# Transposing u instead of silu(u) in a 30-step scan, with a second silu on the transposed tile and new order tables

### Which function is being tuned?

```python
def step(h, _):                              # lax.scan, N_ITERS = 30
    h = h + 0.01 * jnp.tanh(h)
    h = h * jax.nn.sigmoid(h)                # silu
    h = _layernorm(h, ln_w, ln_b)            # over 128 features, eps 1e-5
    h = jnp.einsum('bsc,dc->bsd', h, W) + b
    return (h, None)

x = x + gnn(_layernorm(x), adj)              # 4 relations: masks @ x @ weight[r], summed, + bias
x = x + scan(step, _layernorm(x), 30)        # x: (16, 512, 128) f32
```

### What was edited?

The transpose now reads u rather than v = silu(u). ACT no longer copies the transposed tile as it is: it applies silu to it on the way from PSUM to SBUF (`silu_T`). The row-wise silu stays, since the statistics are taken from v, so silu is applied twice in each step. The order tables of all four engines are new: DVE takes the var of chunks 0 and 1 (before: of chunk 3), POOL that of chunks 2 and 3. The add at the end of the scan moves from the scale entry into one more round of the u entry.

```diff
--- before.py
+++ after.py
@@ -23,19 +23,20 @@
 
 ORDER = {
     "act": (
-        ("silu", 3, 2), ("copy", 2, 2), ("silu", 0, 1), ("copy", 3, 2), ("tanh", 1, 1), ("copy", 0, 1),
-        ("tanh", 2, 1), ("silu", 1, 1), ("tanh", 3, 1), ("silu", 2, 1), ("copy", 1, 1), ("tanh", 0, 0),
+        ("silu_T", 0, 1), ("silu", 3, 2), ("tanh", 1, 1), ("silu_T", 3, 2), ("tanh", 2, 1), ("silu", 1, 1),
+        ("silu_T", 1, 1), ("silu", 2, 1), ("tanh", 0, 0), ("silu_T", 2, 1), ("tanh", 3, 1), ("silu", 0, 0),
     ),
     "dve": (
-        ("u", 2, 1), ("scale", 0, 1), ("stats", 1, 1), ("u", 3, 1), ("stats", 2, 1), ("u", 0, 0), ("stats", 3, 1),
-        ("scale", 1, 1), ("var", 3, 1), ("stats", 0, 0), ("scale", 2, 1), ("u", 1, 0), ("scale", 3, 1),
+        ("stats", 0, 1), ("var", 0, 1), ("scale", 2, 2), ("stats", 3, 2), ("u", 1, 1), ("scale", 0, 1),
+        ("u", 2, 1), ("stats", 1, 1), ("var", 1, 1), ("scale", 3, 2), ("stats", 2, 1), ("u", 0, 0),
+        ("scale", 1, 1), ("u", 3, 1),
     ),
     "pe": (
-        ("bias", 2, 3), ("product", 0, 2), ("bias", 3, 3), ("turn", 1, 2), ("bias", 0, 2), ("turn", 2, 2),
-        ("product", 1, 2), ("turn", 3, 2), ("product", 2, 2), ("bias", 1, 2), ("turn", 0, 1), ("product", 3, 2),
+        ("turn", 3, 2), ("product", 0, 1), ("bias", 2, 2), ("product", 3, 2), ("turn", 1, 1), ("turn", 2, 1),
+        ("bias", 0, 1), ("product", 1, 1), ("bias", 3, 2), ("turn", 0, 0), ("product", 2, 1), ("bias", 1, 1),
     ),
     "pool": (
-        ("var", 2, 2), ("rstd", 2, 2), ("rstd", 3, 2), ("var", 0, 1), ("rstd", 0, 1), ("var", 1, 1), ("rstd", 1, 1),
+        ("var", 3, 2), ("rstd", 3, 2), ("rstd", 1, 1), ("var", 2, 1), ("rstd", 2, 1), ("rstd", 0, 0),
     ),
 }
 
@@ -124,7 +125,7 @@
             return psum[:, i, 0:tiles * D].rearrange("p (j d) -> p j d", d=D)
 
         h_ps = [bank(4 * (c // CPB) + c % CPB, TPC) for c in range(C)]
-        vT_ps = [bank(4 * (c // CPB) + CPB + c % CPB, TPC) for c in range(C)]
+        uT_ps = [bank(4 * (c // CPB) + CPB + c % CPB, TPC) for c in range(C)]
         hT_ps = [psum[:, 4 + r, :] for r in range(R)]
         y_ps = [bank(2 + c, TPC) for c in range(C)]
         warm_ps = bank(7, T)
@@ -171,7 +172,7 @@
         s_stats = sems("s_stats", C)
         s_var = sems("s_var", C)
         s_rstd = sems("s_rstd", C)
-        s_vT_ps = sems("s_vT_ps", C)
+        s_uT = sems("s_uT", C)
         s_vT = sems("s_vT", C)
         s_product = sems("s_product", C)
         s_scaled = sems("s_scaled", C)
@@ -189,10 +190,10 @@
         def run_scan(engine, stages, first=()):
 
 
-            for n in range(N_ITERS + MOST_STEPS_BEHIND):
+            for n in range(N_ITERS + 1 + MOST_STEPS_BEHIND):
                 for name, c, behind in ORDER[engine]:
                     step = n - behind
-                    if 0 <= step < N_ITERS and not (step == 0 and c < CPB and name in first):
+                    if 0 <= step < N_ITERS + (name == "u") and not (step == 0 and c < CPB and name in first):
                         stages[name](c, step)
 
         block = ctx.enter_context(nc.Block())
@@ -363,10 +364,10 @@
 
             def step_turn(c, step):
 
-                pe.wait_ge(s_v[c], step + 1)
+                pe.wait_ge(s_u[c], step + 1)
                 for t in range(TPC):
-                    last = nc.tensor.transpose(vT_ps[c][:, t, :], v[:, c, t, :], ident[:, :])
-                last.then_inc(s_vT_ps[c], 1)
+                    last = nc.tensor.transpose(uT_ps[c][:, t, :], u[:, c, t, :], ident[:, :])
+                last.then_inc(s_uT[c], 1)
 
             def step_product(c, step):
 
@@ -418,10 +419,10 @@
                 act.wait_ge(s_u[c], step + 1)
                 nc.scalar.activation(v[:, c], u[:, c], ACT.Silu).then_inc(s_v[c], 1)
 
-            def step_copy(c, step):
-
-                act.wait_ge(s_vT_ps[c], step + 1)
-                nc.scalar.activation(vT[:, c], vT_ps[c], ACT.Identity).then_inc(s_vT[c], 1)
+            def step_silu_T(c, step):
+
+                act.wait_ge(s_uT[c], step + 1)
+                nc.scalar.activation(vT[:, c], uT_ps[c], ACT.Silu).then_inc(s_vT[c], 1)
 
             for c in range(CPB):
                 step_tanh(c, 0)
@@ -429,7 +430,7 @@
                 step_silu(c, 0)
             for r in range(R):
                 copy_h(1, r)
-            run_scan("act", {"tanh": step_tanh, "copy": step_copy, "silu": step_silu}, first=("tanh", "silu"))
+            run_scan("act", {"tanh": step_tanh, "silu_T": step_silu_T, "silu": step_silu}, first=("tanh", "silu"))
 
         @block.vector
         def _(dve):
@@ -536,6 +537,12 @@
 
             def step_u(c, step):
 
+                if step == N_ITERS:
+
+                    dve.wait_ge(s_h[c], N_ITERS)
+                    nc.vector.tensor_tensor(chunk_of(x1, c), h_ps[c], chunk_of(x1, c), ALU.add)\
+                        .then_inc(s_sum[c], 1)
+                    return
                 dve.wait_ge(s_tanh[c], step + 1)
                 nc.vector.scalar_tensor_tensor(out=u[:, c], in0=tanh_out[:, c], scalar=TANH_SHARE,
                                                in1=h0[:, c] if step == 0 else h_ps[c],
@@ -552,11 +559,6 @@
                 dve.wait_ge(s_rstd[c], step + 1)
                 nc.vector.tensor_tensor(h_ps[c], h_ps[c], over_features(rstd[:, c]), ALU.mult)\
                     .then_inc(s_scaled[c], 1)
-                if step == N_ITERS - 1:
-
-                    dve.wait_ge(s_h[c], N_ITERS)
-                    nc.vector.tensor_tensor(chunk_of(x1, c), h_ps[c], chunk_of(x1, c), ALU.add)\
-                        .then_inc(s_sum[c], 1)
 
             def step_var(c, step):
```

### Where does the old version spend its time?

How to read it: one execution, slowest core, us unless ns; L and a number is a source line. 1 busy time by engine, 2 the same in 40 slices (tenths; PEclk the granted TensorE clock), 3 DMA queues, 4 the chain that set the end, 5 groups by cost and what they waited for, 6 DMA issues and landing times.

```text
span 181.5 us, 3226 instructions; the slowest of 8 cores (179.2 to 181.5 us)
## 1 busy us (share of the span) xinstructions
PE 159.1 (88%) x982; PEld 113.1 (62%) x982; DVE 154.2 (85%) x462; ACT 124.6 (69%) x370; POOL 116.5 (64%) x234
## 2 busy tenths in 40 slices
PE   7259999969999999999999999999999999999961
PEld 2023674847776666766676666666777777776640
DVE  2189985387999999999999999999999999999973
ACT  3000416266888888888888888888888888888840
POOL 4404595134777777777777777777777777777741
PEclk9956999996999999999999999999999999999998
DMA  4891000000000000000000000000000000000012
GB/s 61 99 257 31 0 2 4 0 0 0 7 0 0 0 0 5 0 0 0 4 0 2 2 0 4 0 0 0 0 5 2 0 2 4 0 0 0 0 34 87
DMA packets 2564, 2.77 MB, mean 15 GB/s; under 512 B 497, under 2 KB 1906, under 8 KB 2546
## 3 DMA queue, kind: packets, MB, share of 16 engines
q0 software_dynamic: 576, 1.05, 4.6%
q1 hardware_dynamic: 1970, 1.51, 2.6%
HBM read 3.08 MB, written 0.52 MB: 20 GB/s over the span
## 4 chain that ended last, share of the span: by engine, by line
PE 65%; DVE 17%; ACT 7%; DMA 5%; issue 4%; POOL 0%; POOLq 0%
PE psum L377 25%; PE psum L368 14%; PE psum L386 12%; PE psum L320 9%; DVE psum L553 8%; DVE u L540 6%; ACT tanh_out L414 6%; DMA adjT<-adj_t 5%; PE psum L333 4%; DVE stats L444 1%; DVE x L558 1%; ACT v L419 0%; POOL rstd L250 0%; DVE h L497 0%; DVE xn L462 0%
## 5 line engine op out<-in xcount | busy, mean ns | idle before, releaser
L290 POOL TENSOR_TENSOR rstd<-var,minus_half 128x2 f32<-128x2 f32 x120 | 83.4, 703 | 8.3 <-DVE var L564 0.8
L377 PE MATMUL psum<-w,vT 128*128 128x128 f32 x480 | 82.0, 294 | 0.5 <-ACT vT L424 0.5
L377 PEld LDWEIGHTS psum<-w,vT 128*128 128x128 f32 x480 | 63.8, 193 | 5.3 <-ACT vT L424 0.9
L414 ACT ACTIVATE tanh_out<-psum 128x256 f32<-128x256 f32 x116 | 44.5, 383 | 19.8 <-PE psum L386 19.2
L553 DVE TENSOR_TENSOR psum<-psum,rstd 128x256 f32<-128x256 f32 x120 | 51.1, 426 | 4.4 <-PE psum L377 0.6
L368 PE MATMUL psum<-ident,v 128*128 128x128 f32 x240 | 50.2, 291 | 4.8 <-ACT v L419 1.1
L444 DVE BATCH_NORM_STATS2 stats<-v 128x6 f32<-128x256 f32 x120 | 50.9, 424 | 0.3
L540 DVE SCALAR_TENSOR_TENSOR u<-tanh_out,psum 128x256 f32<-128x256 f32 x116 | 47.5, 409 | 4.1 <-ACT tanh_out L414 0.4
L419 ACT ACTIVATE v<-u 128x256 f32<-128x256 f32 x120 | 49.5, 412 | 1.7 <-DVE u L540 1.7
L424 ACT ACTIVATE vT<-psum 128x256 f32<-128x256 f32 x120 | 44.7, 372 | 3.5 <-PE psum L368 3.4
L286 POOL TENSOR_SCALAR var<-stats 128x2 f32<-128x2 f32 x90 | 19.6, 218 | 34.1 <-DVE stats L444 34.1
(11 more groups left out here) (41 smaller groups left out, 52.1 us busy)
## 6 DMA issues: line engine op xcount, KB each, us to landing
adjT<-adj_t POOLq DMA_DIRECT2D x4, 256.0 KB, 8.5
x<-x SPq DMA_DIRECT2D x4, 128.0 KB, 5.1
out<-x SPq DMA_DIRECT2D x4, 128.0 KB, 1.9
wg<-gnn_weight SPq DMA_DIRECT2D x1, 256.0 KB, 7.7
ident<-units SPq DMA_DIRECT2D x1, 64.0 KB, 8.2
wT<-ffn_w SPq DMA_DIRECT2D x1, 64.0 KB
gnn_bias_rows<-gnn_bias SPq DMA_DIRECT2D x1, 64.0 KB, 5.5
bias<-part SPq DMA_DIRECT2D x3, 0.2 KB, 1.7
```

The source lines that it names most:

```text
L290: nc.gpsimd.tensor_tensor(rstd[:, c], var[:, c], minus_half[:, 0:TPC], ALU.pow)\
L377: last = nc.tensor.matmul(h_ps[c][:, t, :], vT[:, c, t, :], w2[:, :], start=(t == 0), stop=(t == TPC - 1))
L414: nc.scalar.activation(tanh_out[:, c], src, ACT.Tanh).then_inc(s_tanh[c], 1)
```

### What were the times without the change?

| what | value |
|---|---|
| time, median of 3 runs | 183.03 us (182.62 to 183.34) |
| span of the profiled execution, slowest core | 181.5 us (all cores 179.2 to 181.5) |
| PE busy, share of the span | 159.1 us, 88% |
| DVE busy | 154.2 us, 85% |
| ACT busy | 124.6 us, 69% |
| POOL busy | 116.5 us, 64% |
| chain that ended last | PE 65%, DVE 17%, ACT 7%, DMA 5%, issue 4% |
| granted TensorE clock, 60 to 170 us | 1.00 |

### Faster or slower?

Run time went down by 3.0%.

The changed kernel takes 177.89 us (176.98 to 178.08), against 183.19 us for the kernel before: a ratio of 0.9702, with a 95% interval of 0.9676 to 0.9728. It is faster by 5.3 us.

The account below looks back on a forecast made before the run. Bound: a chunk's round trip through in-order queues, no engine full. From 183.0 us, 4.7 for 30 steps and about 0.9 for the final adds, together 5.6, come off: 177.4 us, range 174.3 to 182.0.

Parts of the forecast that it names:

- What set the step before: Steady scan: no engine full; the 4.58 us step is a chunk's round trip through in-order queues, product branch about 3.8.
- What shortened it: Product branch: taking out the 0.46 us from silu to turn shortens it from about 3.8 to 3.4 us.
- The step after: Steady scan: new orders laid out by distances between starts give 4.42 us a step, 4.7 us saved over 30.
- floor for DVE: DVE in each step: second var, both waiting for their own stats, 0.16 us more each; floor about 4.3 us.
- PE's held instructions: PE's queue in each step: one turn and one bias held back behind a product, 0.1 to 0.2 us each.
- The last adds: Scan end: four final adds leave their own scale, 0.38 us waiting each; about 0.9 of 1.5 us comes off.
- The start: Fill and graph stage, ahead of the steady scan: stay as they are, no change in time.
- The way to the other side: Steady scan: two vars stalling DVE, late row-wise silu and held turn make 4.65 us a step, 185 us; slower 0.11.
- The second silu: ACT: the copy becomes a silu of about the same cost, so ACT keeps twelve instructions.

### Why the prediction's number came out and its reason did not

The prediction said 177.4 us in a range of 174.3 to 182.0, faster with 0.82; the time is 177.9 us. The number holds, and the story told for it doesn't; that they came together is in part luck, as the terms below show.

- **What set the step before: this failed.** The prediction called the step of 4.58 us a chunk's round trip through in-order queues, and counted the branch through silu, turn, copy and product as its long part. POOL was set aside, since it needs 3.5 us of work in a step of 4.58 and was 75% busy. The step was set by a ring through that very engine: three var and four rstd in a row on POOL, then 0.81 us to a scale on DVE, 0.34 to the stats behind it, 0.51 back to POOL. Its links in the trace add up to 4.58 us (2.92 for the seven on POOL), and its mark is the wait of 0.95 us of POOL's var for DVE's stats, once in each step.
- **What shortened it: this failed too.** The prediction put the gain on the 0.46 us that silu left in the product branch. With u transposed and silu applied twice under the old tables the kernel took 182.83 us, 0.9982 of before (0.9956 to 1.0007), with a step of 4.590 us as before. The turn waited less, and the bias waited more for the scale. That step of the argument was worth nothing by itself.
- **The main cause of the 5.3 us** is that var work left POOL's queue for DVE's. The kernel before with its old data flow, and only the var of chunk 2 moved from POOL to DVE, took 177.92 us, 0.9728 of before (0.9681 to 0.9774), with a step of 4.413 us; the changed kernel has 4.419. The other way round, the changed kernel with all its var put on POOL took 184.26 us with a step of 4.641, no faster than before the change (1.0036, 1.0005 to 1.0067), although it kept its short product branch; there POOL is not full, but a var on POOL makes the path from stats to scale 0.10 us longer, twice a step. In the changed kernel POOL does two var instead of three, and the two halves of a step are each closed by a var on DVE.
- **The step after: the number was right.** The prediction took 4.42 us, by laying the new orders out by the distances between starts, and 4.42 was measured. How that layout treated POOL's queue is not on record, so the hit does not support the account through the branches. Its floor for DVE, 4.3 us, was 0.1 too low: seven instructions fill 2.20 us of each half. A stats with its own var behind it takes 0.54 us (103.82 to 104.36 in the changed kernel) where the prediction took 0.51, and what stands behind a u starts after 0.32 or 0.33 us where it took 0.31. DVE is nearly full, as it said.
- **PE's held instructions:** the prediction had one turn and one bias held back behind a product, 0.1 to 0.2 us each. In the timeline of the changed kernel one turn is held as forecast (its first matmul starts 0.64 us after its u, that of others 0.45 to 0.57), but two biases are held 0.4 and 0.6 us (they start 0.86 and 1.07 us after their scale, the others 0.49). DVE has no hole there, so this did not lengthen the step.
- **Is it DVE now?** The chain of waits says so, with 69%. But relieving DVE of two var did not shorten the step; it lengthened the ring var, rstd, scale, u, stats from 2.20 to 2.30 us a half. In the changed kernel DVE's queue fills 2.20 us and the ring's links make the same 2.20, of which at most 0.03 us is slack (rstd to scale is 0.84 us there and 0.81 where the scale waits for nothing else), so both would have to give.
- **The last adds:** the prediction took 0.9 us. Moved alone in the kernel before, they gave 1.9 us (ratio 0.9898, 0.9858 to 0.9939), 1.5 of it in the stretch from the 109th scale to the end. That is about the whole of the four waits of 0.38 us and not 0.9 of 1.5: this term was sized too low. In the changed kernel the stretch from the 109th scale to the end is 1.5 us shorter, of which three shorter steps make 0.5; so 1.0 is left. That this is near the 0.9 forecast is luck: the new tables' own ending is longer by 0.7 us than that of the old ones (16.63 against 15.93 us, at the same step), a term that the prediction did not have. In the changed kernel the last scale waits 0.55 us for its rstd and the last add 0.49 us for its bias; with the old tables, one var moved and the adds moved, no such wait is left at the end.
- **The start,** "stays" in the prediction, costs 0.4 us by the mean of the cores, a figure within their spread. Three steps lie in it too and save 0.5 us, so the fill itself is about 0.9 us longer; both kernels with the new tables and u transposed take 24.8 us for this stretch, the five with the old tables, small edits included, 23.7 to 24.4. These parts, 4.1 and 1.5 less 0.4, make 5.2 us. In the prediction's terms the 30 steps gave 5.1 us instead of 4.7 and the end 1.0 instead of 0.9, and the fill took 0.9 back instead of nothing: the misses cancelled.
- **The way to the other side,** a loop longer than before at 4.65 us a step, did not come: the step is 4.42. Its 185 us also leaves out the 0.9 us for the adds, with which it would have been 184.2.
- **The second silu** costs ACT what was said: 383 ns for silu from PSUM where the copy took 372 ns. The new tables do need it: with v transposed under them the kernel took 237.39 us. But the old tables with the var of chunk 2 on DVE and the adds moved, v transposed and one silu, took 176.83 us, 0.9626 of before (0.9588 to 0.9664), at least as fast as the change.

The page "Perfetto Trace Analysis" of the Trainium skill, section "Identifying the Most-Contended Engine", takes the engine with the highest occupancy as the one to relieve. This case's trace disagrees: in the steady part of the kernel before DVE was busy 94% and POOL 75%, and giving DVE one instruction more and POOL one less made the kernel 5.2 us faster by the medians. The Trainium skill's page "Perfetto Trace Analysis", section "Optimization Strategy", has one look at the gaps of the engine to be improved and find the semaphore that each waits for. Done on POOL, which that page's order would not pick first here, this leads from the gap of 0.95 us to the ring.

The moved var saved less than its own 0.30 us between starts. With only the var of chunk 2 moved to DVE the step fell by 0.17 us, because a second ring took over: 2.06 us through DVE's queue from the stats of chunk 1 to the var of chunk 3, 0.24 to its rstd, then 0.66, 0.30, 0.81 and 0.34 back to the stats, 4.41 us in all.

What stays open is which of ring and DVE's queue would bind first in the changed kernel if one were shortened alone, and why its fill and its ending are longer.

### What carries over to other kernels?

In a software-pipelined loop, an engine that is idle a fifth of the time can still set the period, if its whole burst of work sits on a ring: look for one wait of constant length that comes exactly once in each period, walk from it link by link until the same instruction returns, and check that the links add up to the period. Before pricing a shorter branch, ask whether it lies on that ring; and when a change brings new order tables along with new data flow, run each alone, and try the smallest table edit that touches the ring. Expect it to save less than the instruction that it moves: the next ring may be only a little shorter.

### What did the runs show of the hardware?

- A rstd of 128x2 elements on POOL (tensor_tensor with pow) takes 703 ns, more than scale on DVE does for 128x256 (426 ns); what stands behind it starts 0.66 to 0.68 us after it (100.22 to 100.90 in the kernel before), so four of them hold POOL for about 2.7 us of each step.
- On DVE a var that waits for the stats directly in front of it starts 0.46 us after it (103.82 to 104.28), while an unrelated instruction starts 0.34 us after a stats (102.50 to 102.84). The page "VectorE: DVE Perf Modes" of the Trainium skill, section "The DRAIN you can't avoid", reports that in eight chained tensor_copy a semaphore after each costs nothing extra. For this pair, a var that waits for its stats against an instruction that does not, the trace shows 0.12 us, and for it the measurement decides.
- Where the scan step was stretched by PE's waits for v, PE was busy 28.21 us of 40 and its mean granted clock in that stretch was 0.91, so a part of it ran at the lower of the two levels (1.2 rather than 2.4 GHz); with PE busy 37.69 or 35.14 us of 40 it was 1.00.
